# Outer attentions four batches ahead of the inner ones in place of three

## What was changed

The start takes a fourth outer attention, A3, whose attend stage stands beside the maxima of B0, and A2's attend stage now stands beside the maxima of A3. The loop has one step less (1 to 10 in place of 1 to 11, and the tail begins at 12 in place of 13). The tail has one more pair of slots ("next B0", "next B1"). Within the loop the outer instance is numbered one batch higher, and the scaling of norm1's input moves from slot A to slot B0. The work of the slots outside the loop is laid out anew; the split of B0's first parts moves from VectorE to GpSimd.

```diff
-TAIL_STEP = 13
+TAIL_STEP = 12
-LOOP_STEPS = (1, 11)
+LOOP_STEPS = (1, 10)
-INSTANCES = [("A", 0), ("A", 1), ("A", 2)]
+INSTANCES = [("A", 0), ("A", 1), ("A", 2), ("A", 3)]
 for _k in range(NB):
-    INSTANCES += [("B0", _k), ("B1", _k)] + ([("A", _k + 3)] if _k + 3 < NB else [])
+    INSTANCES += [("B0", _k), ("B1", _k)] + ([("A", _k + 4)] if _k + 4 < NB else [])
...
-         ("attend A1", ("A", 1), ("A", 2), ("A", 0)), ("attend A2", ("A", 2), None, ("A", 1)), ("turn to B", None, None, None),
-         ("maxima B0", None, ("B0", 0), None))
+         ("attend A1", ("A", 1), ("A", 2), ("A", 0)), ("attend A2", ("A", 2), ("A", 3), ("A", 1)),
+         ("attend A3", ("A", 3), ("B0", 0), ("A", 2)))
...
-SLOTS = (("B0", ("B0", 0), ("B1", 0), ("A", 2)), ("B1", ("B1", 0), ("A", 3), ("B0", 0)), ("A", ("A", 3), ("B0", 1), ("B1", 0)))
+SLOTS = (("B0", ("B0", 0), ("B1", 0), ("A", 3)), ("B1", ("B1", 0), ("A", 4), ("B0", 0)), ("A", ("A", 4), ("B0", 1), ("B1", 0)))
...
+TAIL = (("first B0", ("B0", 0), ("B1", 0), ("A", 3)), ("first B1", ("B1", 0), ("B0", 1), ("B0", 0)),
+        ("next B0", ("B0", 1), ("B1", 1), ("B1", 0)), ("next B1", ("B1", 1), ("B0", 2), ("B0", 1)),
+        ("second B0", ("B0", 2), ("B1", 2), ("B1", 1)), ("second B1", ("B1", 2), ("B0", 3), ("B0", 2)),
+        ("last B0", ("B0", 3), ("B1", 3), ("B1", 2)), ("last B1", ("B1", 3), None, ("B0", 3)))
...
# TENSOR_WORK, (head, work, kind, batch, bank)
-    "attend A2": [(0, "shift1", "A", 2, "Y"), (2, "norm1", "A", 0, "Y"), (4, "project", "B0", 0, "Y"),
-                  (6, "turn1", "A", 1, "X"), (8, "values", "B0", 0, "Y"), (12, "project", "B1", 0, "Y"),
-                  (14, "turn0", "A", 2, "X")],
-    "turn to B": [(0, "values", "B1", 0, "Y")],
-    "maxima B0": [(1, "norm1", "A", 1, "Y"), (3, "project", "A", 3, "Y"), (5, "route", "A", 0, "Y"),
-                  (10, "shift0", "B0", 0, "Y"), (12, "project", "B0", 1, "Y")],
+    "attend A2": [(1, "shift1", "A", 2, "Y"), (2, "norm1", "A", 0, "Y"), (4, "project", "B0", 0, "Y"),
+                  (6, "turn1", "A", 1, "X"), (8, "values", "B0", 0, "Y"), (10, "shift0", "A", 3, "Y"),
+                  (12, "project", "B1", 0, "Y"), (14, "turn0", "A", 2, "X")],
+    "attend A3": [(1, "shift1", "A", 3, "Y"), (2, "norm_x", "A", 4, "X"), (3, "values", "B1", 0, "Y"),
+                  (4, "norm1", "A", 1, "Y"), (6, "project", "A", 4, "Y"), (7, "turn1", "A", 2, "X"), (9, "route", "A", 0, "Y"),
+                  (11, "shift0", "B0", 0, "Y"), (13, "project", "B0", 1, "Y"), (14, "turn0", "A", 3, "X")],
...
+    "next B1": [(2, "shift1", "B1", 1, "Y"), (4, "norm2", "B", 0, "X"), (4, "project", "B1", 2, "Y"),
...
+                  (15, "norm1", "A", 3, "Y"), (15, "project", "B0", 3, "Y")],
...
# transfers: the parts of A3 ahead of the experts' weights, those of A4 after B0 and B1
+            store_parts(0, "A", 3)
+            stack_heads(0, "A", 3)
             sp.dma_start(w1[:, :, :], fw1.rearrange("e p f -> p e f")).then_inc(w_in, 16)
...
             for kind in ("B0", "B1"):
                 store_parts(0, kind, 0)
                 stack_heads(0, kind, 0)
-            store_parts(0, "A", 3)
-            stack_heads(0, "A", 3)
+            store_parts(0, "A", 4)
+            stack_heads(0, "A", 4)
...
# GpSimd ahead of the loop
-                  (invert_std, "a", 0), (add_to_x, 0), (invert_std, "y", 0), (invert_inner_std, 0), (spread_sum, "A", 0),
-                  (invert_std, "a", 1), (add_to_x, 1), (invert_std, "y", 1), (invert_inner_std, 1), (invert_std, "x", 4),
-                  *((split_parts, "B1", 0, n) for n in range(3)), (spread_sum, "A", 1), *((split_parts, "A", 3, n) for n in range(3)))
+                  *((split_parts, "A", 3, n) for n in range(3)),
+                  (invert_std, "a", 0), (add_to_x, 0), (invert_std, "y", 0), (invert_inner_std, 0), (invert_std, "x", 4), (spread_sum, "A", 0),
+                  *((split_parts, "B0", 0, n) for n in range(3)),
+                  (invert_std, "a", 1), (add_to_x, 1), (invert_std, "y", 1), (invert_inner_std, 1),
+                  *((split_parts, "B1", 0, n) for n in range(3)), (invert_std, "x", 5),
+                  *((split_parts, "A", 4, n) for n in range(3)),
+                  (invert_std, "a", 2), (add_to_x, 2), (invert_std, "y", 2), (invert_inner_std, 2), (spread_sum, "A", 1))
...
# VectorE
-                "attend A2": [(0, normalise, "A", 1, 0)] + [(2, split_parts, "B0", 0, n) for n in range(3)]
-                + [(7, invert_sums, "A", 1, 1), (8, normalise, "A", 1, 1)] + [(8, first_block, 1, n) for n in range(6)]
-                + [(15, invert_sums, "A", 2, 0)],
+                "attend A2": [(0, normalise, "A", 1, 0), (5, norm_x, 4, 2), (7, invert_sums, "A", 1, 1), (8, make_shift, "A", 3, 0, 0), (8, make_shift, "A", 3, 0, 1),
+                              (8, normalise, "A", 1, 1)] + [(h, first_block, 1, n) for n, h in enumerate((9, 9, 11, 12, 13, 14))]
+                + [(15, make_shift, "A", 3, 1, 0), (15, make_shift, "A", 3, 1, 1), (15, invert_sums, "A", 2, 0)],
+                "attend A3": [(0, normalise, "A", 2, 0), (3, norm_x, 5, 0), (4, norm_x, 5, 1), (6, norm_x, 5, 2),
+                              (8, make_shift, "B0", 0, 0, 0), (8, make_shift, "B0", 0, 0, 1), (8, invert_sums, "A", 2, 1), (9, normalise, "A", 2, 1)]
+                + [(h, route, 0, n) for n, h in enumerate((10, 10, 11, 13, 13, 14))]
+                + [(h, first_block, 2, n) for n, h in enumerate((9, 10, 12, 13, 14, 15))]
+                + [(15, make_shift, "B0", 0, 1, 0), (15, invert_sums, "A", 3, 0)],
```

More of the change, by code:

```diff
@@ L141, in place @@
         return PLACE[(kind, k + off)]
-    return 3 * k + 3 * off + {"A": -4, "B0": 3, "B1": 4}[kind]
+    return 3 * k + 3 * off + {"A": -6, "B0": 4, "B1": 5}[kind]
 def ring3(kind, k, off):
-    return PLACE[(kind, k + off)] % 3 if known(k) else {"A": 2, "B0": 0, "B1": 1}[kind]
+    return PLACE[(kind, k + off)] % 3 if known(k) else {"A": 0, "B0": 1, "B1": 2}[kind]
 def turn3(kind, k, off):
@@ L157, in before @@
     if not known(k):
-        return {"A": ("B1", off - 3), "B0": ("A", off + 2), "B1": ("B0", off)}[kind]
+        return {"A": ("B1", off - 4), "B0": ("A", off + 3), "B1": ("B0", off)}[kind]
     n = PLACE[(kind, k + off)]
@@ L416, in run_slot @@
                     stack_heads(k, *bring)
-            NEXT = {"B0": ("B0", 1), "B1": ("B1", 1), "A": ("A", 4), "first B0": ("B0", 1), "first B1": ("B1", 1),
-                    "second B0": ("B0", 2), "second B1": ("B1", 2)}
+            NEXT = {"B0": ("B0", 1), "B1": ("B1", 1), "A": ("A", 5), "first B0": ("B0", 1), "first B1": ("B1", 1),
+                    "next B0": ("B0", 2), "next B1": ("B1", 2), "second B0": ("B0", 3), "second B1": ("B1", 3)}
             for b in range(2):
@@ L538, in step @@
                         what(k, *args)
[L540 to L542 removed]
+            WORK = [(split_parts, "B0", 1, 0), (split_parts, "B0", 1, 1), (split_parts, "B0", 1, 2), (invert_std, "a", 3), (add_to_x, 3), (invert_std, "z", -1),
+                    (split_parts, "B1", 1, 0), (split_parts, "B1", 1, 1), (split_parts, "B1", 1, 2), (invert_std, "y", 3),
+                    (invert_inner_std, 3), (invert_std, "x", 6), (split_parts, "A", 5, 0), (split_parts, "A", 5, 1), (split_parts, "A", 5, 2),
                     (spread_sum, "A", 2)]
@@ L565, in _ @@
             for what, *args in (*((split_parts, "B0", 2, n) for n in range(3)), (invert_std, "z", 0),
-                                *((split_parts, "B1", 2, n) for n in range(3)), (invert_std, "z", 1)):
+                                *((split_parts, "B1", 2, n) for n in range(3)), (spread_sum, "A", 3),
+                                *((split_parts, "B0", 3, n) for n in range(3)), (invert_std, "z", 1),
+                                *((split_parts, "B1", 3, n) for n in range(3)), (invert_std, "z", 2)):
                 what(TAIL_STEP, *args)
@@ L579, in _ @@
             last_std(0, 0)
-            invert_std(TAIL_STEP, "z", 2)
+            invert_std(TAIL_STEP, "z", 3)
             add_result(0, 0, 1)
@@ L744, in _ @@
             for slot in START:
-                if slot[0] == "turn to B":
+                if slot[0] == "attend A3":
                     pe.wait_ge(row3_in, 16 * 3)
@@ L780, in _ @@
             end = TAIL_STEP
-            probs_v(end, "B1", 2, 3, 0)
-            probs_v(end, "B1", 2, 3, 1)
+            probs_v(end, "B1", 3, 3, 0)
+            probs_v(end, "B1", 3, 3, 1)
             pe.wait_ge(s_max, 16 * len(INSTANCES))
             up(0, 0)
-            work(end, "turn1", "B1", 2, "X")
+            work(end, "turn1", "B1", 3, "X")
             pe.wait_ge(e_done, 16 * len(INSTANCES))
             up(1, 1)
-            work(end, "context", "B1", 2, "X")
+            work(end, "context", "B1", 3, "X")
             pe.wait_ge(o_saved, 2 * len(INSTANCES))
             down(0, 0)
-            work(end, "mix", "B", 2, "X")
+            work(end, "mix", "B", 3, "X")
             up(2, 0)
@@ L794, in _ @@
             up(3, 1)
```

(108 more changed lines are left out.)

17 lines of the change are left out of this document (4 added, 13 removed), and 37 rows, old and new, of the table TENSOR_WORK.

## What the kernel has to compute

```python
x = x + layernorm(attention(layernorm(x)))                 # "A", scale 1/sqrt(128)
n1 = ln(layernorm(x)) * g1 + b1                            # norm1
p = softmax(mean(n1) @ mha_rw + mha_rb)                    # route
y = layernorm(x) + sum(p[m] * (attention_m(n1) @ wo[m] + bo[m]) for m in (0, 1))   # "B0", "B1", mix
n2 = ln(y) * g2 + b2                                       # norm2
z = y + sum(top2_p[e] * gelu(n2 @ w1[e]) @ w2[e] for e in top2(softmax(mean(n2) @ rw + rb)))
out = x + layernorm(z)
```

## The kernel as it stood

| | |
|---|---|
| median of 3 runs | 929.38 us |
| profiled execution, its own time | 930.2 us |
| span of its profile | 928.2 us |
| granted TensorE clock, mean | 0.983 |
| PE busy (share of the span) | 850.3 us (92%) |
| DVE busy | 720.4 us (78%) |
| ACT busy | 636.9 us (69%) |
| POOL busy | 263.8 us (28%) |
| row maxima on DVE, 768 of them | 685 ns each |
| exponentials on ACT, 768 of them | 597 ns each |
| one split on POOL: subtract, cast, subtract | 1176, 610, 1157 ns |

### Profiler output for the unedited kernel

The page is one execution under the profiler, slowest core; times in us unless marked ns, Lnnn a source line. Parts: engine busy times, 40 slices in busy tenths (PEclk is TensorE's granted clock), DMA queues, the critical chain, the costliest instruction groups (busy, mean ns, idle before and its releaser), DMA issues.

```text
span 928.2 us, 25189 instructions
## 1 busy us (share of the span) xinstructions
PE 850.3 (92%) x7652; PEld 505.7 (54%) x7652; DVE 720.4 (78%) x1865; ACT 636.9 (69%) x1384; POOL 263.8 (28%) x412
## 2 busy tenths in 40 slices
PE   3587599999999999999999999999999997978995
PEld 2233355555565655565556565655556554534885
DVE  7665687888888888888888878787879795753666
ACT  2257377787778787777777777777777776646651
POOL 5202423232324232333233333323232121100233
PEclk9999799999999999999999999999999999989998
DMA  5522522222222222222222222232323135110011
GB/s 153 104 41 91 104 79 81 72 84 69 81 67 75 75 75 77 70 82 69 85 63 75 74 72 82 64 89 61 93 59 94 42 54 96 34 28 2 12 40 41
DMA packets 56534, 65.18 MB, mean 70 GB/s; under 512 B 5723, under 2 KB 50396, under 8 KB 51868
## 3 DMA queue, kind: packets, MB, share of 16 engines
q1 hardware_dynamic: 54754, 63.74, 26.2%
q10 hardware_dynamic: 1728, 0.79, 0.3%
HBM read 42.69 MB, written 20.97 MB: 69 GB/s over the span
## 4 chain that ended last, share of the span: by engine, by line
PE 77%; DVE 5%; issue 5%; DMA 4%; ACT 4%; POOL 2%; DVEq 1%; ACTq 0%; SPq 0%; POOLq 0%
PE o_ps L718 21%; PE e_ps L700 20%; PE s_ps L690 17%; PE miscY L641 4%; PE miscX L616 3%; DMA ks<-part_scratch 3%; PE miscY L647 3%; ACT probs L817 2%; PE miscX L681 2%; PE miscY L628 2%; DVE rowmax L1038 2%; DMA qs<-shiftrow 1%; PE miscX L672 1%; PE o_ps L774 1%; PE miscX L679 1%
## 5 line engine op out<-in xcount | busy, mean ns | idle before, releaser
L1038 DVE TENSOR_REDUCE rowmax<-s_ps 128x2 f32<-128x512 f32 x768 | 515.3, 685 | 140.3 <-PE s_ps L690 136.2
L817 ACT ACTIVATE probs<-e_ps 128x512 f32<-128x512 f32 x768 | 444.0, 597 | 174.7 <-PE e_ps L700 168.6
L690 PE MATMUL s_ps<-ks,qs 126*128 126x256 bf16 x1536 | 299.0, 276 | 25.0 <-DMA ks<-part_scratch 15.7
L700 PE MATMUL e_ps<-qs,ks 128*128 128x256 bf16 x1536 | 298.4, 276 | 14.0 <-ACT probs L817 7.8
L718 PE MATMUL o_ps<-probs,vext 128*32 128x256 f32 x3072 | 247.6, 395 | 0.1
L700 PEld LDWEIGHTS e_ps<-qs,ks 128*128 128x128 bf16 x1536 | 120.1, 98 | 153.2 <-ACT probs L817 88.5
L690 PEld LDWEIGHTS s_ps<-ks,qs 126*128 126x128 bf16 x1536 | 148.3, 99 | 56.9 <-DVE rowmax L1038 20.9
L718 PEld LDWEIGHTS o_ps<-probs,vext 128*32 128x32 f32 x3072 | 60.8, 108 | 82.5 <-issue 77.5
L357 POOL TENSOR_TENSOR rest<-qk,parts 128x512 f32<-128x512 f32 x46 | 54.1, 1176 | 136.6 <-ACT parts L857 136.6
L365 POOL TENSOR_TENSOR parts<-rest,parts 128x512 bf16<-128x512 f32 x46 | 53.2, 1157 | 3.7
L823 ACT ACTIVATE heads_out<-o_ps 128x256 f32<-128x256 f32 x96 | 36.2, 377 | 17.7 <-PE o_ps L718 14.3
(11 more groups left out here) (127 smaller groups left out, 856.1 us busy)
## 6 DMA issues: line engine op xcount, KB each, us to landing
part_scratch<-parts SPq DMA_DIRECT2D x48, 384.0 KB, 2.7
qs<-part_scratch SPq DMA_DIRECT2D x48, 192.0 KB
ks<-part_scratch SPq DMA_DIRECT2D x48, 192.0 KB
qs<-part_scratch SPq DMA_DIRECT2D x48, 128.0 KB
ks<-part_scratch SPq DMA_DIRECT2D x48, 128.0 KB
qs<-part_scratch SPq DMA_DIRECT2D x48, 64.0 KB
ks<-part_scratch SPq DMA_DIRECT2D x48, 64.0 KB
out<-result SPq DMA_DIRECT2D x16, 128.0 KB, 1.8
```

Source lines behind the costliest of these rows:

```text
L690: last = pe.matmul(s_ps[h % 2][:, q * T:(q + 1) * T], qs[r][0:SHIFT, h, q * 128:(q + 1) * 128], ks[r][0:SHIFT, h, :], start=True, stop=True)
L700: last = pe.matmul(e_ps[h % 2][:, q * T:(q + 1) * T], ks[r][:, h, q * 128:(q + 1) * 128], qs[r][:, h, :], start=True, stop=True)
L817: act.activation(probs[:, h, :], e_ps[h % 2][:, :], ACT.Exp).then_inc(e_done, 1)
L1038: dve.tensor_reduce(rowmax[:, h // HALF, :, h % HALF:h % HALF + 1], s_ps[h % 2][:, :].rearrange("p (q n) -> p q n", q=QT), AX_X, ALU.max). ...
```

## Forecast, written ahead of the run

TensorE was taken to be limited at times by waiting for q and k parts to return stacked from device memory. Loop and tail -4.5 us, start +7, sum +2.5, 931.5 us; 8 in 10 between 925 and 937.

## Timing with the edit

Slower: a run takes 1.1% more time than it did.

| | before | after |
|---|---|---|
| median | 929.2 us (6 runs, 927.57 to 929.68) | 939.35 us (6 runs, 937.07 to 942.3) |
| ratio, 95% interval | | 1.0114 (1.0094 to 1.0134) |
| profiled execution, its own time | 930.2 us | 942.3 us |
| span of its profile | 928.2 us | 940.5 us |

A forecast was written before the change was run, and what follows sets the result against it.

The forecast's parts named there:

- A loop step taken out: Loop: one step fewer saves 48.05 us, the distance between two stores a step apart.
- The tail pair put in: Tail: one more pair of inner slots costs 43.5 us, from 42.6 us plus its norm1 and projection.
- The start loses 7 us: Start, last maxima of A2 to those of B0: two full slots take 43.5 us against the old 36.5.
- The first reduction of B0: Start, first of the two slots: 23.5 us for B0's chain of norm1, project, split, store and stack.
- The wait for B0's parts stays: Start: the first slot can't hand over before B0's parts are stacked, so filling the gap keeps that wait.
- The strongest way to the other side: Start: B0's parts land within A2's slot, both slots take 17.8 us, the start costs nothing; 924 us.
- The sum: Whole kernel: 4.5 us given back by loop and tail, 7 us lost at the start, +2.5 us, 931.5 us.
- The rival that the merging of the half-empty slots was itself the loss: Start, raised with a follow-up: merged slots are slow, so keeping the gap takes 939 us or less; no chance given.

## Afterwards

### Why the prediction was wrong

The kernel became 10.2 us slower (929.2 to 939.35 us). The main cause is the start, where one more full attention slot now stands: in the traces it lasts 15.1 us longer, and the rest of the change wins back only 2.7. Two delays in it can be taken out, and account for the 10 us. The first scores of the inner attention B0 wait 5.2 us for its parts to come back stacked from device memory, and TensorE runs at half clock behind that; with that stack loaded from parts already stored, the kernel took 932.97 us, 6.4 less. And VectorE's split of the bias row meets GpSimd's split of A3's parts in the slot of A1; with the row's four operations moved one slot earlier, it took 935.31 us, 4.0 less. With both, 929.25 us, as before the change.

Point by point:

- *A loop step taken out gives 48.05 us.* Held: 47.8 to 47.9 us a step in both traces, TensorE busy for 99% of the loop.
- *The tail pair put in costs 43.5 us.* Near: 45.7 us in the profiled execution. From the loop's start to the last maxima the traces give 2.7 us won, not 4.5. The reason given, that such a pair idles for transfers of its own, was shown: with B1's stacks of the tail fed from parts already stored, pairs fell from 43.6 and 45.3 to 39.7 us, and the kernel, which had B0's stack fed so too, from 932.97 to 919.0 us. That is a part of what such a pair costs. The rest, 39.7 us against 31.9 for two of the loop's slots, wasn't tried.
- *The start loses 7 us.* This is the step that failed: it lost 15.1 us. The largest piece was put at nothing: the forecast has no term for what stands ahead of A2's attend stage, and that ended 4.8 us later (84.23 against 79.46 us). The change puts A3's projection, values and split there, and GpSimd's split met VectorE's row; A1's slot took 21.4 us in place of 17.8, and 17.1 with the row moved. The other 1.2 us of the 4.8 stood ahead of that slot, where the traces of the changed start differ among themselves by more (61.4 to 64.0 us). Two more pieces were in the sum and sized too small. The first reduction of B0 was put at 23.5 us behind that point, and came at 25.3 (109.50 - 84.23); from there to the end of B0's maxima 20, and measured were 21.5. So of the 8.1 us missed 4.8 are ahead of A2, 1.8 in the chain of B0's parts and 1.5 in the slot of A3.
- *The wait for B0's parts stays.* It did: 6.4 us before, 5.2 after. It was in the forecast's 23.5 us, so it isn't what was missed, though it is the largest thing that could be won: with B0's stack fed early, A3's slot fell from 26.2 to 19.8 us. What it cost before the change is open. The kernel before with the same feeding had a start no shorter (its last maxima of B0 at 118.54 against 115.94 us), but there the feeding brought a new wait of 3.7 us for another transfer.
- *The strongest way to the other side was that B0's parts land in time, both slots take 17.8 us, and then 924 us.* With that wait taken away by other data the kernel took 932.97 us: the two slots still need 40.5 us where the clock holds, not 35.6, as TensorE alone is busy for 17.6 and 18.2 us in them. In the loop a slot takes 16.0 us (47.9 / 3).
- *The sum.* 929.4 - 4.5 + 7 is 931.9, not 931.5 us; this changes nothing above.

The rival that the merging of the half-empty slots was itself the loss fell: with the lead of four and the old gap kept the kernel took 942.15 us, no less than with the gap filled. With B0's stack in the start and B1's in the tail loaded early in both kernels, the changed one took 919.0 us and the one before 922.42, so the loss of 10 us isn't there where these waits are gone. Which of the two is faster stays open, as the intervals overlap and the one before had the new wait named above. What remains open is the rest of the start. With both delays out, the last maxima of B0 still come 4.7 us later than before the change (120.65 against 115.94): the two full slots take 40.5 us where the old stretch took 36.5. That this is their fill is read from TensorE's busy times, not tried.

The half clock was seen as the traces show it: TensorE waited 2.29 us in A1's slot, and about 2 us after it pairs of score matmuls took 0.63 us in place of 0.38 for some 3 us (1.2 in place of 2.4 GHz). The Trainium skill, page "TensorE: Matmul & The Clock Gate", section "What's actually happening", says that the gate follows how busy the array has lately been; the trace agrees in that the clock fell behind a wait. The fall is not certain: of four traces with this same wait of 2.3 us three had it (the slot took 21.4 us), and in the fourth the clock held through the slot (19.8 us).

### What to carry to other kernels

- Before you fill a gap in a pipeline, ask which chain ends in it. Work put into the gap doesn't shorten the chain: TensorE waited 6.4 us for B0's parts in the gap, and still 5.2 us in the slot that filled it.
- A pair of slots without the outer attention took 42.8 to 45.3 us, three slots with it 47.9. With the pair's transfers out of the way it took 39.7. Price a stage with the slots that will stand beside it.
- When a piece is moved to another slot, list what runs on the neighbouring engines at that moment, small one-partition operations among them: 1.3 us of delay on VectorE (0.92 + 0.40) became 4 us of time.
- When an experiment takes a wait away by moving a transfer, look for a new wait behind that transfer before you price the old one.

### What the runs showed of the hardware

A subtraction of one row of 256 numbers on VectorE took 1.33 us while GpSimd subtracted a 128x512 tile, and 0.41 us alone; a cast of the row 0.62 beside GpSimd's cast and 0.22 to 0.27 alone, while GpSimd's own operations kept their 1.15 and 0.61 us. The row's subtraction, begun 0.10 us behind GpSimd's, ended 0.28 us behind it (65.47 and 65.19 us). The Trainium skill, page "SBUF — State Buffer", section "Who interferes with whom", says that a VectorE instruction with two SBUF inputs contends with a GpSimd instruction that reads SBUF, and that the shared port pair is an exclusive lock; the trace agrees for the subtraction, with 0.92 us lost by a row of one partition. That the lock is what delayed it is the page's account; the trace shows the two in time.
